# A decoder layer in float32: the projection add behind the low parts where no query pair is left, reordered weight conversions, and a reordered end of the memory stage

**Profile.** The page is one execution under the profiler, slowest core; times in us unless marked ns, Lnnn a source line. Parts: engine busy times, 40 slices in busy tenths (PEclk is TensorE's granted clock), DMA queues, the critical chain, the costliest instruction groups (busy, mean ns, idle before and its releaser), DMA issues.

```text
span 742.7 us, 10999 instructions
## 1 busy us (share of the span) xinstructions
PE 700.6 (94%) x3562; PEld 582.4 (78%) x3562; DVE 513.9 (69%) x1089; ACT 350.4 (47%) x1042; POOL 98.9 (13%) x105
## 2 busy tenths in 40 slices
PE   8999899998999989999999999999999997898886
PEld 7878688886887768888887888887888876676664
DVE  3773867777616787767679677678676567577676
ACT  4444655554334354544455454357444346445341
POOL 0174300000111221011011011011020000001000
PEclk9999999999999999999999999999999998999998
DMA  9888500003234548324235443343633133111101
GB/s 328 308 268 258 196 3 1 1 0 128 86 127 150 169 150 261 118 88 133 89 115 160 151 141 99 99 141 96 216 114 106 66 114 99 52 44 49 58 15 56
DMA packets 69997, 90.14 MB, mean 121 GB/s; under 512 B 4224, under 2 KB 47232, under 8 KB 69952
## 3 DMA queue, kind: packets, MB, share of 16 engines
q1 hardware_dynamic: 65344, 81.18, 34.0%
q10 hardware_dynamic: 4608, 8.39, 3.0%
HBM read 62.29 MB, written 27.26 MB: 121 GB/s over the span
## 4 chain that ended last, share of the span: by engine, by line
PE 79%; DVE 9%; issue 5%; DMA 2%; ACT 2%; POOL 2%; SPq 0%; POOLq 0%; DVEq 0%; ACTq 0%
PE bank L877 20%; PE bank L808 18%; PE bank L632 14%; PE bank L946 6%; PE bank L998 6%; PE bank L778 5%; PE bank L973 4%; PE bank L623 1%; DMA raw<-in_L_attn_Wo 1%; DVE probs L1728 1%; PE bank L745 1%; DVE negmax L1710 1%; PE bank L711 1%; DVE forms L1341 1%; PE bank L667 1%
## 5 line engine op out<-in xcount | busy, mean ns | idle before, releaser
L877 PE MATMUL bank<-regA,oT 128*128 128x512 f32 x768 | 182.6, 391 | 1.4 <-DVE oT L1341 1.4
L877 PEld LDWEIGHTS bank<-regA,oT 128*128 128x128 f32 x768 | 143.1, 188 | 31.2 <-DVE oT L1341 1.8
L1268 ACT ACTIVATE probs<-bank,negmax 128x128 f32<-128x128 f32 x256 | 90.1, 377 | 43.9 <-DVE negmax L1710 43.9
L808 PE MATMUL bank<-xnT,forms 128*128 128x512 f32 x384 | 97.2, 397 | 3.6 <-DVE qbuf L1544 2.9
L1028 ACT CAST oT<-bank 128x512 fp32r<-128x512 f32 x64 | 37.6, 588 | 106.3 <-PE bank L998 103.3
L808 PEld LDWEIGHTS bank<-xnT,forms 128*128 128x128 f32 x384 | 70.0, 188 | 19.1 <-DVE qbuf L1544 4.6
L808 PE MATMUL bank<-regC,forms 128*128 128x512 f32 x288 | 74.9, 398 | 0.7 <-DVE qbuf L1544 0.7
L632 PE MATMUL bank<-regC,xnT 128*128 128x512 f32 x256 | 68.4, 399 | 0.0
L1028 ACT CAST pT<-bank 128x512 fp32r<-128x512 f32 x64 | 35.1, 592 | 69.7 <-PE bank L973 69.4
L998 PE MATMUL bank<-pT,v_ring 128*128 128x512 f32 x192 | 51.1, 403 | 17.0 <-issue 17.0
L946 PEld LDWEIGHTS bank<-k_ring,qbuf 128*128 128x128 f32 x512 | 63.2, 194 | 2.7
(11 more groups left out here) (148 smaller groups left out, 1091.4 us busy)
## 6 DMA issues: line engine op xcount, KB each, us to landing
q_dram<-qbuf SPq DMA_DIRECT2D x32, 512.0 KB, 2.9
qbuf<-q_dram SPq DMA_DIRECT2D x31, 512.0 KB, 4.6
raw<-in_L_attn_Wo SPq DMA_DIRECT2D x8, 1024.0 KB, 8.0
raw<-in_L_xattn_Wo SPq DMA_DIRECT2D x4, 2048.0 KB, 10.0
wq_raw<-in_L_xattn_Wq SPq DMA_DIRECT2D x16, 512.0 KB, 4.3
k_ring<-keys_dram SPq DMA_DIRECT2D x32, 128.0 KB, 3.3
v_raw<-vals_dram SPq DMA_DIRECT2D x64, 64.0 KB, 3.4
rawk<-in_L_xattn_Wv SPq DMA_DIRECT2D x4, 512.0 KB, 3.9
```

The lines of the kernel that those rows point to most:

```text
L808: last = nc.tensor.matmul(k_bank[:, :], forms[:, p[1], a, i, c, :], right(b)[:, c, :], start=j == 0, stop=j == 5)
L877: last = nc.tensor.matmul(bank[7][:, :], oT[:, a, h, :], wo[:, b, h, :], start=h == 0 and i == 0, stop=h == GH - 1 and i == 2)
L1268: last = nc.scalar.activation(probs[:, bb, p, :], bank[bb][:, p * P:(p + 1) * P], ACT.Exp, bias=negmax[:, bb, p:p + 1], accum_out=rowsum[: ...
```

**Starting point.**

| | before |
|---|---|
| timed runs, median | 746.28 us |
| the profiled execution: its time, its span | 744.54 us, 742.7 us |
| mean granted TensorE clock | 0.986 |
| PE busy | 700.6 us (94%) |
| VectorE busy | 513.9 us (69%) |
| ScalarE busy | 350.4 us (47%) |
| PE's share of the chain that ended last | 79% |
| VectorE's share of that chain; "issue" | 9%; 5% |

**Task.**

```python
x = x + memory_attention(layernorm(x, eps=1e-5))     # 8 memory heads are used
#   q = elu(h @ Wq.T + bq) + 1;  out = ((q @ M) / (q @ z + 1e-6)) @ Wo.T
x = x + cross_attention(layernorm(x), ctx)           # b = 16, 64 latents + 64 context rows
#   k, v from concat([ctx, latents]) @ Wk, @ Wv  (4 groups of 128)
#   q = latents @ Wq  (4 groups x 8 heads of 128)
#   attn = softmax(q k^T / sqrt(128)) ; out = (attn @ v) @ Wo
x = x + experts(layernorm(x))                        # router 512 -> 64, softmax, top 8
#   out = flat * sum(top 8) + weights @ expert_bias
```

**Modification.**

- Attention steps without a pair: VectorE takes the low parts of the transposed probabilities first and adds the projection after them. With a pair the add stays ahead.
- At t = 0 of a group ScalarE converts four heads of the output weights ahead of the transposes and four at the end of the step. VectorE does likewise: two heads (with a pair) or none ahead, up to four behind the low parts, the other four at the end.
- End of the memory stage: the values' weights (512 KB x 2) are loaded into the other half of their buffer once the folding is done and converted in steps 16 and 17; VectorE's `add_memory(5)` moves behind `memory_step(16)`. The keys' weights take the first half.
- The rows of the bias and of z are loaded from ScalarE's queue at i = 4, not from SyncE's at m = 5. `mem`'s second half is loaded at m = 6.
- TensorE waits for the last key product (`klat` 7) ahead of the second pair product, not the first.
- In the lead pairs VectorE's output-weight conversions move behind three of the sums.

```diff
--- before.py
+++ after.py
@@ -403,19 +403,19 @@
                 sp.dma_start(ctx_raw[:, 2 * i:2 * i + 2, :], ctx_tiles[:, 2 * i:2 * i + 2, :])\
                   .then_inc(ctx_loaded[i], 16)
 
-            def load_wkv(w, halves=(0, 1)):
+            def load_wkv(w, raw, halves=(0, 1)):
 
                 for i in halves:
-                    sp.dma_start(wkv_raw[:, w, 2 * i:2 * i + 2, :], (wv_rows, wk_rows)[w][:, 2 * i:2 * i + 2, :])\
+                    sp.dma_start(wkv_raw[:, raw, 2 * i:2 * i + 2, :], (wv_rows, wk_rows)[w][:, 2 * i:2 * i + 2, :])\
                       .then_inc(wkv_loaded[w][i], 16)
 
             sp.dma_start(ctx_raw[:, 0, :], ctx_tiles[:, 0, :]).then_inc(ctx_loaded[0], 16)
-            load_wkv(0, (0,))
+            load_wkv(0, 0, (0,))
             sp.dma_start(ctx_raw[:, 1, :], ctx_tiles[:, 1, :]).then_inc(ctx_loaded[4], 16)
-            load_wkv(0, (1,))
+            load_wkv(0, 0, (1,))
             for i in range(1, 4):
                 load_ctx(i)
-            load_wkv(1)
+            load_wkv(1, 1)
             for i in range(4):
                 sp.dma_start(resid[:, 2 * i:2 * i + 2, :], x_tiles[:, 2 * i:2 * i + 2, :])\
                   .then_inc(x_loaded[i], 16)
@@ -427,11 +427,7 @@
                   .then_inc(wqa_loaded[i], 16)
             sp.wait_ge(tr_done, tr("ctx", NT - 1) + 1)
             for m in range(MH):
-                if m == 5:
-                    sp.wait_ge(tr_done, tr("wqa", 3) + 1)
-                    sp.dma_start(bq_all, bq_heads.broadcast_to([P, MH, P])).then_inc(rows_loaded, 16)
-                    sp.dma_start(z_all, attn_z.rearrange("(a m) n -> a m n", a=1).broadcast_to([P, MH, P]))\
-                      .then_inc(rows_loaded, 16)
+                if m == 6:
                     sp.wait_ge(tr_done, tr("mem", EARLY - 1) + 1)
                     sp.dma_start(mem[:, :, :], mem_heads[:, MH // 2:MH, :]).then_inc(mem_loaded, 16)
                 if m >= 2:
@@ -440,6 +436,7 @@
                              woa_heads[m]).then_inc(woa_loaded[m % 2], 16)
 
             sp.wait_ge(fold_done, MH)
+            load_wkv(0, 1)
             sp.dma_start(wo_raw, wo_rows[:, 0:GH, :]).then_inc(wo_loaded, 16)
             def load_pair(p):
                 sp.wait_ge(form_lo, 4 * p)
@@ -460,8 +457,7 @@
             sp.wait_ge(tr_done, tr("wo", MH - 1) + 1)
             sp.dma_start(wq_raw[:, :, :], wq_rows[:, :, 0:2 * P]).then_inc(wq_loaded, 16)
             sp.wait_ge(rden_ready, 2 * NT)
-            for w in range(2):
-                load_wkv(w)
+            load_wkv(1, 0)
             load_pair(1)
             for r in range(3):
                 sp.wait_ge(kv_written[r], kv_count(r, 32))
@@ -594,6 +590,7 @@
 
             for p in range(PAIRS):
                 form_sums(p)
+
             for k in range(2 + NT, 2 + 2 * NT):
                 root(k)
 
@@ -843,13 +840,13 @@
                 pe.wait_ge(q_summed, 7 * p[0] + 4)
                 pair_product(p, Z, S4, lambda b: x_block(1, 1, b))
 
-            for k in (6, 7):
-                pe.wait_ge(mm_act, mm_act_count(mm("klat", k)))
-            pe.wait_ge(sig_lo, 2 * NT)
+            pe.wait_ge(mm_act, mm_act_count(mm("klat", 6)))
             for p in range(LEAD + 1):
                 pair = (p, p % 2)
                 product_1(pair)
                 if p == 0:
+                    pe.wait_ge(mm_act, mm_act_count(mm("klat", 7)))
+                    pe.wait_ge(sig_lo, 2 * NT)
                     pe.wait_ge(t_lo, 2)
                 product_6(pair)
                 if p == LEAD:
@@ -1077,12 +1074,12 @@
             def half_blocks(k):
                 return tr_bank(k)[:, :].rearrange("p (a c n) -> p a c n", a=2, c=2)
 
-            def wkv_high(w, wkv, loads, chunks=range(KC)):
+            def wkv_high(w, wkv, loads, raw, chunks=range(KC)):
 
                 for c in chunks:
                     if c % 2 == 0:
                         act.wait_ge(wkv_loaded[w][c // 2], 16 * loads)
-                    high(wkv(0, w)[:, c, :], wkv_raw[:, w, c, :]).then_inc(wkv_hi, 1)
+                    high(wkv(0, w)[:, c, :], wkv_raw[:, raw, c, :]).then_inc(wkv_hi, 1)
 
             def ctx_high(t):
                 tr_high(tr("ctx", t), ctxT[:, 0, :, t * P:(t + 1) * P], blocks(tr("ctx", t)))
@@ -1107,9 +1104,9 @@
                 save_kv(mm("vctx", t), t, vals_dram[0, t * P:(t + 1) * P, :])
 
             ctx_high(0)
-            wkv_high(0, wkv1, 1, (0, 1))
+            wkv_high(0, wkv1, 1, 0, (0, 1))
             ctx_high(1)
-            wkv_high(0, wkv1, 1, (2, 3))
+            wkv_high(0, wkv1, 1, 0, (2, 3))
             ctx_high(2)
             ctx_high(3)
             save_value(0)
@@ -1120,7 +1117,7 @@
                     ctx_high(2 * t + 1)
                 save_value(t)
                 if t == 3:
-                    wkv_high(1, wkv1, 1)
+                    wkv_high(1, wkv1, 1, 1)
 
             def memory_wq(m):
                 tr_high(tr("wqa", m), wqaT(0, m // 4)[:, m % 4, :, :], blocks(tr("wqa", m)))
@@ -1143,6 +1140,10 @@
                     x_high(i + 1)
                 if i:
                     memory_wq(i - 1)
+                if i == 4:
+                    act.dma_start(bq_all, bq_heads.broadcast_to([P, MH, P])).then_inc(rows_loaded, 16)
+                    act.dma_start(z_all, attn_z.rearrange("(a m) n -> a m n", a=1).broadcast_to([P, MH, P]))\
+                       .then_inc(rows_loaded, 16)
                 if i == NT - 1:
                     memory_wq(i)
                 if 0 <= i - 3 < EARLY:
@@ -1187,8 +1188,10 @@
             for i in range(2 * NT + 4):
                 if i < 2 * NT + 2:
                     memory_step(i)
-                else:
-                    wkv_high(i - 2 * NT - 2, wkv2, 2)
+                if i in (2 * NT, 2 * NT + 1):
+                    wkv_high(0, wkv2, 2, 1, (2 * (i % 2), 2 * (i % 2) + 1))
+                if i == 2 * NT + 2:
+                    wkv_high(1, wkv2, 2, 0)
                 if output_in(i):
                     latent_high(output_in(i) - 1)
 
@@ -1280,11 +1283,8 @@
                     summed_high(pair + 1, slot)
                 if t == 0 and not first_step:
                     act.wait_ge(wo_loaded, 16 * g + 16)
-                    for h in range(GH):
-                        if h < GH - 1:
-                            act.wait_ge(wo_used, (GH - 1) * (g - 1) + h + 1)
-                        else:
-                            act.wait_ge(proj_done, 8 * g)
+                    for h in range(4):
+                        act.wait_ge(wo_used, (GH - 1) * (g - 1) + h + 1)
                         wo_high(g, h)
                 if last_group and t >= 2:
                     save_expert_xn(t - 2)
@@ -1300,6 +1300,10 @@
                     act.wait_ge(pv_done, 2 * n + bb + 1)
                     high(oT[:, 0, :, bb * S:(bb + 1) * S],
                          bank[4 + bb][:, :].rearrange("p (h s) -> p h s", h=GH)).then_inc(oT_hi, 1)
+                if t == 0 and not first_step:
+                    act.wait_ge(proj_done, 8 * g)
+                    for h in range(4, GH):
+                        wo_high(g, h)
                 if t % 2 == 0 and has_pair(g, t + 3):
                     direct_high(pair + 2, (slot + 1) % 2)
                 if last_group and t == 1:
@@ -1368,17 +1372,17 @@
                 moments(src)
                 scaled(k, src, dst, done)
 
-            def wkv_low(w, wkv, n, chunks=range(KC)):
+            def wkv_low(w, wkv, n, raw, chunks=range(KC)):
 
                 for c in chunks:
                     dve.wait_ge(wkv_hi, n + c + 1)
-                    low(wkv(1, w)[:, c, :], wkv_raw[:, w, c, :], wkv(0, w)[:, c, :]).then_inc(wkv_lo, 1)
+                    low(wkv(1, w)[:, c, :], wkv_raw[:, raw, c, :], wkv(0, w)[:, c, :]).then_inc(wkv_lo, 1)
 
             for t in range(NT):
                 cols = slice(t * P, (t + 1) * P)
                 tr_low(tr("ctx", t), ctxT[:, 1, :, cols], blocks(tr("ctx", t)), ctxT[:, 0, :, cols])
                 if t < 2:
-                    wkv_low(0, wkv1, 0, (2 * t, 2 * t + 1))
+                    wkv_low(0, wkv1, 0, 0, (2 * t, 2 * t + 1))
 
             def x_moments(r):
 
@@ -1401,7 +1405,7 @@
                                         ALU.subtract, ALU.mult).then_inc(xn_ready, 1)
 
             x_moments(0)
-            wkv_low(1, wkv1, KC)
+            wkv_low(1, wkv1, KC, 1)
 
             def x_low(k, t):
                 tr_low(k, xn_tile(1, t), half_blocks(k), xn_tile(0, t))
@@ -1500,11 +1504,15 @@
             for i in range(2 * NT + 4):
                 if i < 2 * NT + 2:
                     memory_step(i)
-                else:
-                    wkv_low(i - 2 * NT - 2, wkv2, (i - 2 * NT) * KC)
+                if i == 2 * NT:
+                    add_memory(output_in(i - 1))
+                if i in (2 * NT, 2 * NT + 1):
+                    wkv_low(0, wkv2, 2 * KC, 1, (2 * (i % 2), 2 * (i % 2) + 1))
+                if i == 2 * NT + 2:
```

(36 more changed lines are left out.)

**Estimate beforehand.** TensorE was taken as the limit apart from short holes made by VectorE's order. The holes filled, 11.4 + 1.5 + 2.2 + 0.7 + 2.5 + 1.4 = 19.7 us, gave 726.5 us, range 721.5 to 732.5.

**Outcome.** Faster: a run takes 2.8% less time than it did.

The changed kernel took 724.3 us, the median of 4 runs (722.06 to 726.23), against 745.13 us for the kernel before (743.97 to 746.40, 4 runs). The ratio is 0.9719 with a 95% interval of [0.9682, 0.9756], so 20.8 us less. The profiled span went from 742.7 to 721.7 us.

What follows compares the result with a forecast made beforehand.

Steps and rivals of the forecast that it cites:

- 1.43 us in each of eight steps, and all of it off the period.: Steps without a pair: low parts first close a 1.43 us hole in eight steps, 11.4 us in all.
- At t = 0 of the last group 1.5 us of 4.12.: Last group's first step: of the 4.12 us hole about 1.3 stays, end conversions delay the next maxima; gain 1.5 us.
- 0.7 us each at t = 0 of groups 1 and 2.: First steps of groups 1 and 2: about 0.7 us gained in each, 1.4 us together.
- 2.2 us at the end of the memory stage, 0.7 for the last key product, 2.5 in the lead pairs: 5.4.: Scaled-signal wait freed, 2.2 us; last key product's wait hidden behind a pair product, 0.7; lead pairs' conversions moved, 2.5.
- The start may move 2 us either way.: Kernel start, left open: bias and z rows share the key stores' queue, worth perhaps 2 us either way.
- The way to be slower: Key stores queue, conversions stall steps after each t = 0, other waits replace 1.43 us holes: about 750 us; slower 0.01.

**Why the prediction was right, and which of its steps were off.**

**The main cause.** In the attention steps without a query pair, VectorE used to add the projection of the tile before ahead of the low parts of the transposed probabilities, and TensorE's value product stood 1.43 us for them. With the low parts first the hole closes. Put in alone, this edit took 730.57 us where the kernel before took 741.3 to 747.1 in eight runs (ratio 0.9849 [0.9808, 0.9889]), with 14.3 us less in the stretches of the trace where it acts. Taken out of the changed kernel, it left 739.28 us, and 11.8 us came back in the same stretches, or 13.4 if the last group's first two steps are compared at the full clock. This is well over half of the 21.0 us between the profiled spans (742.7 and 721.7 us).

**The forecast was 726.5 us (721.5 to 732.5); measured were 724.3 us.** The sum was 19.7 us. The two profiled spans, counted from the first memory output product on (the start before it left out), differ by the same 19.7 us. That the sums agree to the tenth is luck: the steps without a pair and t = 0 of groups 1 and 2 gave 1.9 us more than forecast, t = 0 and 1 of the last group and the stages up to the first attention step 1.9 us less, and part of the gain was TensorE's clock, which the sum did not have.

**"1.43 us in each of eight steps, and all of it off the period."** The mechanism held, and the size was low. The period of the expert steps (the steps of the last group from t = 2 on) fell from 14.33 to about 12.65 us, that is 1.68 and not 1.43. Over the six holes from t = 2 of the last group on, the gain was 9.55 us, 1.59 for each. One of these steps, t = 3, gained only 1.23 us, and a new wait of 0.37 us stands in it. In the chain of waits the "issue" piece of 1.43 us between projection and value product is gone. The kernel before, then the changed one, where 0.02 us is left:

```profile
661.30 1.43 issue
662.73 0.95 PE bank L998 x3
```

```profile
659.88 1.40 PE bank L874 x6
661.28 0.02 issue
661.30 0.69 DVE resid L1716
```

Why a hole gives more than its 1.43 us shows in two start times. The last six matmuls of the projection in the kernel before:

```profile
659.75 1.55 PE L877 MATMUL bank<-regA,oT 128*128 128x512 f32 x6
```

Before, the value product started 2.98 us after the last six matmuls of the projection (659.75 to 662.73). After, it started 1.38 us behind them (659.72 to 661.10): 1.60 less for a wait written as 1.43. The profile counts idle time from the modelled end of the last matmul, which is written with 0.39 us, while unhindered matmuls follow each other every 0.23 (1.38 for six). The next instruction would have started 0.17 us before that end. The rest is in the value product itself: its six matmuls took 1.63 us behind the wait and 1.53 without one.

**"At t = 0 of the last group 1.5 us of 4.12."** Rightly, the hole of 4.12 us, in which TensorE waited behind the weight conversions, was not counted in full. With the next step's 1.43 that made 2.9 us, and 2.24 us were measured (27.94 to 25.70). The hole shrank to 0.42 us. But four low parts of the output weights (2.49 us on VectorE) now stand ahead of the attention output's low part, and four ahead of the next step's maxima, and TensorE waits 1.33, 1.11 and 0.74 us. With the last four shortened to 8 columns the waits of 1.11 and 0.74 us vanished. The prediction saw these conversions coming.

What it left out is the clock. In the changed kernel's profile the granted clock was 0.61 from 620 to 624 us, behind the wait of 1.11 us. The kernel before had a low clock here too, 0.51 and 0.63 from 620 to 628 us, so the 2.24 us are not those of the waits alone. Where nearly the same waits kept the clock at 1.00, in a kernel that differed only in the order of the lead pairs, the two steps took 24.17 us instead of 25.70. The split of the conversions itself does not seem to help in this place. With it the two steps took 0.7 us more than with the moved add alone, and the low clock took the same 1.7 us in both profiles (what the windows' granted clock lacks to 1.00, times their length).

**"0.7 us each at t = 0 of groups 1 and 2."** Splitting the weight conversions there gave 1.03 us each (315.78 to 313.72 us), again more than the 0.73 us of idle time.

**"2.2 us at the end of the memory stage, 0.7 for the last key product, 2.5 in the lead pairs: 5.4."** This is the step that failed in part: 4.15 us were measured from the first memory output product to the second attention step (189.93 to 185.78).

The memory stage came near its 2.2 us by luck. The wait of 2.17 us went, but one of 1.13 us stands behind it and one of 0.40 us at the next tile:

```profile
176.26 0.65 PE L620 MATMUL bank<-ident,xn 128*128 128x128 f32 x4 [0.40 <-DVE xn L1367]
```

Followed from instruction to instruction, the waits alone gave 0.6 us (2.32 us gained at the first, 1.23 and 0.52 given back at the other two). Another 1.5 us are the clock. In the kernel before it fell behind the wait of 2.17 us (0.62 from 172 to 176 us), and in the changed one it stayed at 1.00 there. In two other kernels with the old memory stage it fell as well (0.57 in the same window of one, 0.77 and 0.80 in two windows of the other), and in four more with the new stage it did not. The prediction had no clock in this place.

With only the lead pairs' order put back in the changed kernel, 2.06 us of the 4.15 stayed. So the memory stage and the removed wait for the last key product together gave 2.06 us there, and the 0.7 for that wait was gone: TensorE started the pairs 0.9 us earlier and waited for VectorE's sums instead. The lead order with it gave 3.31 us up to the first step's scores, and lost 1.22 in that step. There the faster pairs ran into the chain that prepares the next pair's weights. ScalarE used to wait 1.38 us for TensorE before the high part and now waits 2.10 us for the load. The TensorE wait at its end grew from 0.66 to 1.87 us:

```profile
261.70 0.62 ACT L1025 CAST forms<-wq_raw 128x512 fp32r<-128x512 f32 x1 [2.10 <-DMA wq_raw<-in_L_xattn_Wq]
262.17 0.42 DVE L1345 TENSOR_TENSOR v_ring<-v_raw,v_ring 128x256 fp32r<-128x256 f32 x1
262.51 0.68 DVE L1345 TENSOR_TENSOR forms<-wq_raw,forms 128x512 fp32r<-128x512 f32 x1
```

Moving two VectorE operations out of the way of this chain didn't shorten the step (14.35 us, with slower operations on GpSimd in it), and they had held the chain's low part up by 0.16 us at most. The prediction had added the lead pairs' holes without asking what their own supply could follow.

**"The start may move 2 us either way."** The changed kernel's profile was 1.30 us faster up to the first memory output product. That can't be credited to the change: five profiles with the new queues took 91.5 to 95.1 us for it, three with the old ones 90.2 to 92.8, and the mean is 2 us higher with the new ones. Part of the difference is there before any moved load: the first transposes of the folded weights started at 41.0 to 43.7 us, and the first of the moved loads was issued at 50.8 us or later. Another part is the clock, which fell in this stretch in six profiles and not in the two with the shortest starts (90.2 and 91.5 us).

That the moved loads cost time is not excluded. With the add put back and the new queues, six runs took 13.0 us more than four with only the attention edits and the old queues, and the stretches behind the start explain 7.9 of them. No run moves only these loads, so their worth stays open.

**The way to be slower** (key stores queueing, late conversions stalling the steps behind every t = 0, and new waits in place of each closed hole, near 750 us) did not come about. In the steps with pairs the late conversions opened no wait. TensorE has 8 us of other matmuls there between the scores and the transposes. Only the last group, whose steps have no pair, showed the stall.

**What to carry to other kernels.**

In an engine's list, an operation that waits for late work must not stand ahead of one whose input is already there and for which the bottleneck engine waits. Look in the timeline for an idle bracket followed by a short operation nobody needs yet, and swap the two where the later one's input is ready. When holes are closed in a stage, follow its supply chain (load, conversion, sums) to the next stage, since the time saved may come back there. Deferred work moves the stall to the first step that has nothing else to run. Compare variants by the distance between the same two instructions: here the start of the kernel scattered by 5 us, and most stretches behind it by 0.1. Look at the granted clock beside each distance, since a stretch at a lower clock is longer without any change of its order.

**What the runs showed of the hardware that was not expected.**

**Closing a hole gives more than its idle time.** For 1.43 us shown, it gave 1.59 us on average over six holes and 1.68 in most expert steps. For 0.73 us shown it gave 1.03.

**TensorE's clock falls behind waits, but not each time.** In or behind the waits of 4.12 and 3.52 us in the last group the granted clock fell (windows at 0.51 and 0.66), and after the 2.17 us of the old memory stage it fell in three profiles of three. After the series of 1.33, 1.11 and 0.74 us it fell in some profiles and stayed at 1.00 in others, with almost the same waits. The windows of the changed kernel (length, PE busy, instructions, granted clock, DMA share, GB/s), and under them those of the kernel in which two low parts of VectorE were moved behind the next pair's:

```profile
620.00:624.00 4.00, 3.26 (x14) 0.61 0.75 215
624.00:628.00 4.00, 4.00 (x27) 0.96 0.02 7
```

```profile
624.00:628.00 4.00, 4.00 (x14) 0.50 0.55 154
628.00:632.00 4.00, 4.00 (x19) 0.66 0.00 0
```

This changed a stretch of two steps from 24.17 us, where the clock stayed at 1.00, to 25.70 and 27.21 us. The Trainium skill, "TensorE: Matmul & The Clock Gate", section "What's actually happening", says that the gate passes either half or all of the pulses and that the point of the change varies from run to run. The windows at 0.50 and 1.00 agree with the first. Here more than the point varied: behind nearly the same waits the clock fell in some profiles and not in others.

**GpSimd and VectorE slowed each other.** A sum on GpSimd took 1.11 instead of 0.73 us, and a low part on VectorE 0.95 instead of 0.42, when they overlapped. That is one profile, in which a value low part was moved beside the sum.
